# A relational graph layer on one core: five of ten edge tiles per part go through stage one as two fp32r parts with a pure one-hot

### Which function is being tuned?

```python
# x [6250, 256], weight [16, 256, 256], 206250 edges sorted by dst, all fp32
transformed = jnp.einsum('ni,rio->rno', h, weight)
msg = transformed[rel_type, src] * norm
out = jax.ops.segment_sum(msg, dst, num_segments=h.shape[0])
x = layernorm(x + out)          # over the 256 features, eps 1e-5
```

### Which lines change?

Rows 2 to 6 of every part (from block 1 on) take another way through stage one. ScalarE writes the gathered row times norm, rounded to fp32r, to `upper_rows`; VectorE subtracts it from the fp32 product and writes the remainder to `lower_rows`; the one-hot loses its multiplication by norm and is written as fp32r; TensorE multiplies both parts with it, two fp32r matmuls for each half in place of one plain fp32 matmul. The one-hot buffers become 7 for plain tiles and 5 for split ones, and there are 4 pairs of part buffers. VectorE makes the remainder of a tile four steps after its place in the order of the one-hots; ScalarE's part waits for the row to land.

```diff
-    RING = 11
-    WIDE_FROM, WIDE = 2, 17
+    RING, HOTS, SPLITS = 7, 5, 4
+    SPLIT_ROWS = (2, 3, 4, 5, 6)
+    LOWER_ROW_LAG = 4
...
+    is_split = [b > 0 and step.row % PT in SPLIT_ROWS for b, step in flat]
...
+        def split_left(eng, n):
+
+            if order_of[n] >= SPLITS:
+                eng.wait_ge(tiles_summed, signals(split_steps[order_of[n] - SPLITS]))
...
+            def lower_row(n):
+
+                if not 0 <= n < len(flat) or not is_split[n]:
+                    return
+                b, step = flat[n]
+                slot = order_of[n] % SPLITS
+                dve.wait_ge(upper_rows_made, order_of[n] + 1)
+                dve.scalar_tensor_tensor(out=lower_rows[:, slot, :], in0=rows[:, step.row, :],
+                                         scalar=meta[:, b % SLOTS, 3, step.row:step.row + 1],
+                                         in1=upper_rows[:, slot, :].bitcast(F32),
+                                         op0=ALU.mult, op1=ALU.subtract).then_inc(lower_rows_made, 1)
...
-                        dve.tensor_scalar(spread_at(n)[:, 0:width], iota[:, 0:width],
-                                          key[:, b % SLOTS, step.column:step.column + 1],
-                                          meta[:, b % SLOTS, 3, step.row:step.row + 1],
-                                          ALU.is_equal, ALU.mult).then_inc(spreads_made, 1)
+                        if is_split[n]:
+                            dve.tensor_scalar(spread_at(n)[:, 0:width], iota[:, 0:width],
+                                              key[:, b % SLOTS, step.column:step.column + 1], None,
+                                              ALU.is_equal).then_inc(spreads_made, 1)
+                        else:
...
+                    lower_row(n - LOWER_ROW_LAG)
...
+            def upper_row(n):
+
+                b, step = flat[n]
+                act.wait_ge(*arrival(b, step.row))
+                split_left(act, n)
+                act.activation(upper_rows[:, order_of[n] % SPLITS, :], rows[:, step.row, :], ACT.Copy,
+                               scale=meta[:, b % SLOTS, 3, step.row:step.row + 1]).then_inc(upper_rows_made, 1)
...
+                    if sums and is_split[start_of[b] + t]:
+                        upper_row(start_of[b] + t)
                     for part in evacuated_at.get(start_of[b] + t - EVAC_LAG, ()):
                         evacuate(part)
...
-                        if step.row not in arrived:
+                        if is_split[n]:
+                            pe.wait_ge(lower_rows_made, order_of[n] + 1)
+                        elif step.row not in arrived:
...
-                                ins = pe.matmul(
-                                    ps_a[:, g % OPEN, h, (begin - zero) * R:(stop - zero) * R],
-                                    rows[:, step.row, h * P:(h + 1) * P],
-                                    spread_at(n)[:, (begin - step.first) * R:(stop - step.first) * R],
-                                    start=opens[part] == n, stop=False, skip_group_check=True)
+                                left = ([half[:, order_of[n] % SPLITS, :] for half in (upper_rows, lower_rows)]
+                                        if is_split[n] else [rows[:, step.row, :]])
+                                for k, row in enumerate(left):
+                                    ins = pe.matmul(
+                                        ps_a[:, g % OPEN, h, (begin - zero) * R:(stop - zero) * R],
+                                        row[:, h * P:(h + 1) * P],
+                                        spread_at(n)[:, (begin - step.first) * R:(stop - step.first) * R],
+                                        start=opens[part] == n and k == 0, stop=False, skip_group_check=True)
```

More of the change, by code:

```diff
@@ L152, in build @@
     ends_before = [sum(1 for end in ends if end < n) for n in range(len(flat))]
[L154 to L160, removed]
+    is_split = [b > 0 and step.row % PT in SPLIT_ROWS for b, step in flat]
+    split_steps = [n for n in range(len(flat)) if is_split[n]]
+    plain_steps = [n for n in range(len(flat)) if not is_split[n]]
+    order_of = {n: k for steps in (split_steps, plain_steps) for k, n in enumerate(steps)}
+    last_user = [(split_steps[order_of[n] - HOTS] if order_of[n] >= HOTS else -1) if is_split[n] else
+                 (plain_steps[order_of[n] - RING] if order_of[n] >= RING else -1) for n in range(len(flat))]
+    hot_width = max((step.end - step.first) * R for n, (b, step) in enumerate(flat) if is_split[n])
+    hot_width = -(-hot_width // 16) * 16
     EVAC_LAG = 4
@@ L223, in build @@
         sample = sb("sample", [P, SC])
-        below = sb("below", [P, SC, BOUNDS])
         hit_row = sb("hit_row", [P, 2])
@@ L259, in build @@
         spread = sb("spread", [P, RING, WMAX])
+        hot = sb("hot", [P, HOTS, hot_width], F32R)
+        upper_rows = sb("upper_rows", [P, SPLITS, F], F32R)
+        lower_rows = sb("lower_rows", [P, SPLITS, F], F32R)
         xr = sb("xr", [P, F])
@@ L269, in build @@
         flag_i = sb("flag_i", [1, 1], I32)
-        w_raw = sb("w_raw", [P, 2, KH, F])
         w_parts = sbf("w_parts", [P, R, KH, 2, F], F32R)
         a_hi = sbf("a_hi", [P, 2, KH, R, SB], F32R)
-        a_lo = sbf("a_lo", [P, 2, KH, R, SB], F32R)
+        a_lo_even = sbf("a_lo_even", [P, KH, R, SB], F32R)
+        early = ExitStack()
+        below = early.enter_context(nc.sbuf_tensor("below", [P, SC, BOUNDS], F32))
+        w_raw = early.enter_context(nc.sbuf_tensor("w_raw", [P, 2, KH, F], F32))
+        early.close()
+        a_lo_odd = sbf("a_lo_odd", [P, KH, R, SB], F32R)
+        a_lo = (a_lo_even, a_lo_odd)
         fast.close()
@@ L312, in build @@
                                              for n in range(2 * SROW, 2 * SROW + 3 * BOUNDS, BOUNDS))
[L313 to L316, removed]
         def spread_at(n):
[L320 to L325, removed]
+            return hot[:, order_of[n] % HOTS, :] if is_split[n] else spread[:, order_of[n] % RING, :]
+        def split_left(eng, n):
+            if order_of[n] >= SPLITS:
+                eng.wait_ge(tiles_summed, signals(split_steps[order_of[n] - SPLITS]))
         hit_cmp = z_rows.rearrange("p n f -> p (n f)")[:, 0:2 * SROW].rearrange("p (q e) -> p q e", q=2)
@@ L406, in build @@
         a_lower_made = sem("a_lower_made")
+        upper_rows_made = sem("upper_rows_made")
+        lower_rows_made = sem("lower_rows_made")
         rows_in = [sem(f"rows_in{n}") for n in range(GROUPS * SURE // 2)]
@@ L756, in lower_part @@
                     at_g = slice(g * GN, g * GN + nodes)
-                    dve.tensor_tensor(a_lo[:, b % 2, h, :, at_g],
+                    dve.tensor_tensor(a_lo[b % 2][:, h, :, at_g],
                                       ps_a[:, g % OPEN, h, 0:nodes * R].rearrange("p (n r) -> p r n", r=R),
@@ L790, in tile_block @@
                             dve.wait_ge(tiles_summed, signals(last_user[n]))
-                        dve.tensor_scalar(spread_at(n)[:, 0:width], iota[:, 0:width],
-                                          key[:, b % SLOTS, step.column:step.column + 1],
-                                          meta[:, b % SLOTS, 3, step.row:step.row + 1],
-                                          ALU.is_equal, ALU.mult).then_inc(spreads_made, 1)
+                        if is_split[n]:
[3 more added lines that the diff above has]
+                        else:
+                            dve.tensor_scalar(spread_at(n)[:, 0:width], iota[:, 0:width],
+                                              key[:, b % SLOTS, step.column:step.column + 1],
+                                              meta[:, b % SLOTS, 3, step.row:step.row + 1],
+                                              ALU.is_equal, ALU.mult).then_inc(spreads_made, 1)
+                    lower_row(n - LOWER_ROW_LAG)
                     for part in evacuated_at.get(n - LOWER_LAG, ()):
@@ L948, in product @@
                           start=n == 0, stop=False, skip_group_check=True)
-                ins = pe.matmul(zk[:, 0:F], a_lo[:, ak, h, r, :], w_parts[:, r, h, 0, :],
+                ins = pe.matmul(zk[:, 0:F], a_lo[ak][:, h, r, :], w_parts[:, r, h, 0, :],
                                 start=False, stop=n == KH * R - 1, skip_group_check=True)
```

### Where does the old version spend its time?

How to read it: one execution, slowest core, us unless ns; L and a number is a source line. 1 busy time by engine, 2 the same in 40 slices (tenths; PEclk the granted TensorE clock), 3 DMA queues, 4 the chain that set the end, 5 groups by cost and what they waited for, 6 DMA issues and landing times. The chain is left out here.

```text
span 2054.2 us, 33329 instructions
## 1 busy us (share of the span) xinstructions
PE 1945.8 (95%) x11962; PEld 1815.5 (88%) x11962; DVE 1227.1 (60%) x3388; ACT 268.4 (13%) x557; POOL 1536.4 (75%) x1649
## 2 busy tenths in 40 slices
PE   5899999999999999999999999999999999999998
PEld 4899999899889888898899889898998888988887
DVE  5766666565656565656565656556565656565553
ACT  1211111111111111111111111111111111111110
POOL 7777777777777777777777777777777777777774
PEclk8999999999999999999999999999999999999999
DMA  6544434333433343434343434334333433343332
GB/s 207 146 114 118 114 113 118 113 114 113 117 112 114 113 118 113 115 112 118 113 114 112 117 113 115 112 113 118 113 114 113 118 113 114 112 117 114 112 111 73
DMA packets 107712, 238.97 MB, mean 116 GB/s; under 512 B 31226, under 2 KB 55642, under 8 KB 107482
## 3 DMA queue, kind: packets, MB, share of 16 engines
q0 software_dynamic: 77760, 212.43, 36.1%
q1 hardware_dynamic: 29342, 21.02, 3.5%
q10 hardware_dynamic: 440, 3.32, 0.4%
HBM read 230.23 MB, written 9.72 MB: 117 GB/s over the span
## 5 line engine op out<-in xcount | busy, mean ns | idle before, releaser
L560 POOL DMA_INDIRECT rows<-in_x,idx x1614 | 1528.3, 947 | 491.6 <-issue 356.4
L988 PE MATMUL ps_a<-spread,rows 128*128 128x96 f32 (+7 forms) x5700 | 1062.4, 320 | 73.5 <-DMA rows<-in_x,idx 27.1
L988 PEld LDWEIGHTS ps_a<-spread,rows 128*128 128x128 f32 x5700 | 873.0, 192 | 148.3 <-issue 45.9
L947 PE MATMUL ps_z<-w_parts,a_hi 128*128 128x512 f32 x1568 | 809.0, 517 | 1.0 <-DVE a_lo L757 1.0
L757 DVE TENSOR_TENSOR a_lo<-ps_a,a_hi 128x512 fp32r<-128x512 f32 x392 | 251.5, 683 | 729.8 <-ACT a_hi L862 729.8
L791 DVE TENSOR_SCALAR spread<-ps_i,key,meta 128x192 f32<-128x192 f32 (+8 forms) x1290 | 517.1, 462 | 4.5 <-PE ps_a L988 4.4
L949 PE MATMUL ps_z<-w_parts,a_lo 128*128 128x256 f32 x1568 | 439.8, 280 | 0.0
L862 ACT ACTIVATE a_hi<-ps_a 128x512 fp32r<-128x512 f32 x392 | 212.4, 594 | 1597.6 <-PE ps_a L988 1597.6
L947 PEld LDWEIGHTS ps_z<-w_parts,a_hi 128*128 128x128 f32 x1568 | 299.0, 191 | 5.0 <-DVE a_lo L757 1.1
L949 PEld LDWEIGHTS ps_z<-w_parts,a_lo 128*128 128x128 f32 x1568 | 299.1, 191 | 1.8
L988 PE MATMUL ps_a<-w_raw,rows 128*128 128x208 f32 (+7 forms) x1452 | 270.8, 317 | 11.4 <-DMA rows<-in_x,idx 8.0
(11 more groups left out here) (75 smaller groups left out, 247.9 us busy)
## 6 DMA issues: line engine op xcount, KB each, us to landing
rows<-in_x,idx POOLq DMA_INDIRECT x1614, 2.8
xr<-in_x SPq DMA_DIRECT2D x48, 128.0 KB
out<-z_rows SPq DMA_DIRECT2D x48, 128.0 KB
w_raw<-in_L_gnn_weight SPq DMA_DIRECT2D x16, 256.0 KB, 3.2
raw<-packed SPq DMA_DIRECT2D x192, 20.0 KB
packed<-in_src ACTq DMA_DIRECT2D x1, 805.7 KB, 6.5
packed<-in_dst ACTq DMA_DIRECT2D x1, 805.7 KB, 7.5
packed<-in_edge_type ACTq DMA_DIRECT2D x1, 805.7 KB, 9.7
```

Of the source, the lines that this page charges most:

```text
L560: pool.indirect_dma_start(rows[:, row, :], None, x, bass.IndirectOffsetOnAxis(ap=index, axis=0)).then_inc(arrived, 16)
L947: pe.matmul(zk, a_hi[:, ak, h, r, :], w_parts[:, r, h, :, :].rearrange("p a f -> p (a f)"), start=n == 0, stop=False, skip_group_check=True)
L988: ins = pe.matmul(ps_a[:, g % OPEN, h, (begin - zero) * R:(stop - zero) * R], rows[:, step.row, h * P:(h + 1) * P], spread_at(n)[:, (begin ...
```

### What were the times without the change?

| what | value |
|---|---|
| time, median of 3 | 2055.61 us |
| the profiled execution: its time, its span | 2055.9 us, 2054.2 us |
| TensorE matmul busy | 1945.8 us (95%), 11962 instructions |
| VectorE busy | 1227.1 us (60%) |
| ScalarE busy | 268.4 us (13%) |
| GpSimd busy | 1536.4 us (75%), of it the gathers 1528.3 us, x1614 |
| mean granted TensorE clock | 0.992 of full |

### What happened to the run time?

The edit cost 1.3% of the run time.

The changed kernel takes 2082.41 us (median of 6 runs, 2081.31 to 2086.62) against 2055.60 us: ratio 1.0133, 95% interval 1.012 to 1.0146. It is slower by some 27 us.

The account below looks back on a forecast made before the run. The prediction took GpSimd's unbroken row of gathers as the bound, 1614 x 1.25 = 2018 us, with the last starting at 2029.67 us. Only the tail would move, by 1 to 2 us less, giving 2054.0 us, range 2050 to 2062 us.

Parts of the forecast that it names:

- GpSimd sets the pace and TensorE's saving is off the path: GpSimd and TensorE: unbroken gathers fill 2018 us; nearly none of TensorE's 300 us saving lies on the path.
- a split tile saves 0.3 to 0.4 us of TensorE: TensorE, 240-column tile of about 0.97 us: splitting saves some 0.3 to 0.4 us if fp32r makes weight loads the limit.
- all tiles together save 300 us: TensorE, whole kernel: 960 split tiles save about 300 us of its work.
- VectorE gets some 390 us more and still has room: VectorE: 960 remainders, from a 0.41 us addition, add some 390 us to 1227 us, which still fits.
- the gathers stay at 0.95 us, 1614 x 1.25 us in one row: GpSimd: each gather takes 0.95 us with 0.30 us before it, so 1614 x 1.25 = 2018 us.
- the rival of the prediction: GpSimd: two-SBUF-operand remainders stretch gathers 0.06 us, every second of 960, adding 29 us, giving 2084 us; slower side 0.22.
- this side: Whole kernel: slower by over 0.2%, chance 0.22.
- the tail gives 1 to 2 us: Kernel end, after the last gather starts at 2029.67 us: TensorE's smaller backlog makes the sum 1 to 2 us less.

### Why was the prediction wrong?

The main cause: the new VectorE instruction that makes `lower_rows` (the remainder) reads two tensors from SBUF (`rows` and `upper_rows`), and a GpSimd gather that starts while enough of it is still to run is held: it ends 0.82 us after that instruction, up to 0.29 us late. The gathers are the kernel's pace, so each held gather moves the end: 235 of them lost 26.9 us, and the span grew by 27.2 us. With one of the two operands taken from PSUM, and everything else of the change in place, the kernel took 2060.2 us against 2060.0 us for the kernel before on the same chip, and the mean gather took 949 ns, where in the changed kernel it took 964 ns; with 958 spare instructions of the same shape added to the kernel before, and one buffer fewer for one-hots, it took 2133.2 us, with the mean gather at 994 ns.

- **That GpSimd sets the pace and TensorE's saving is off the path: right.** The gathers' busy time grew by 27.0 us and the span by 27.2 us, with the same 491.6 us of idle time around the gathers. With the stretch removed, the ratio to the kernel before was 1.000 (0.9991 to 1.001), so TensorE's shorter tiles bought nothing.
- **That a split tile saves 0.3 to 0.4 us of TensorE: right, at the low end.** A 224-column tile with its product started every 0.80 us after the change. In the trace of before, the first matmul of such a tile starts at 1000.19 us and that of the next tile at 1001.30 us, so it took 1.11 us. That all tiles together save 300 us is not shown: TensorE's busy time fell by 144 us, at a mean granted clock of 0.947 and not 0.992, and it now waits 238 us for the remainders.

```profile
1000.19 0.92 PE L988 MATMUL ps_a<-spread,rows 128*128 128x224 f32 x4
...
1001.30 0.97 PE L988 MATMUL ps_a<-spread,rows 128*128 128x240 f32 x4
```

- **That VectorE gets some 390 us more and still has room: right, the size a little low.** The 958 remainders took 458.8 us, 0.479 us each, and VectorE ended at 75% busy. Reckoning only whether the work fits was the gap: what mattered was which memory it reads while it runs.
- **That the gathers stay at 0.95 us, 1614 x 1.25 us in one row: this is the step that failed.** The sum of the prediction takes the gather's time as a constant and gives no reason; after the change the mean gather took 964 and not 947 ns, and 1614 of them 27.0 us more. Only the rival of the prediction lets gathers stretch, by at most 0.06 us, the distance from the median to the longest gather between 800 and 1600 us, 1006 ns. No VectorE instruction that reads two SBUF tensors takes 0.3 us or more in that stretch. Even so, its longest gather was itself a held one, as the rows below show: it starts 0.23 us into a 0.41 us instruction of VectorE and ends 0.82 us after that. So 0.06 us was what happened to be left of that instruction, and not the price of a collision. In the first blocks of the same trace, where VectorE splits the weights with two SBUF tensors, a gather took 1.38 us at 54.07 us, and the longest took 1.445 us.

```profile
1385.67 0.41 DVE L747 TENSOR_SCALAR z_rows<-z_rows,z_mv,z_rstd 128x256 f32<-128x256 f32 x1
1385.90 1.01 POOL L560 DMA_INDIRECT rows<-in_x,idx  x1 [0.30 <-issue]
```

- **That, in the rival, every second remainder costs 0.06 us, which gives 2084 us: named, nearly exact, and by luck.** Of 958 remainders not 480 but some 235 held a gather, and each lost 26.9 / 235 = 0.114 us, twice as much. The two errors cancel. A chance of 0.22 for this side was low for a kernel whose pace is one engine's unbroken row of instructions.
- **That the tail gives 1 to 2 us: mis-sized, at 0.3 us.** Counted from the start of the last gather, ScalarE's last evacuation began after 2036.42 - 2029.67 = 6.75 us before and after 2063.17 - 2056.72 = 6.45 us with the change, and the last block's first product followed 0.3 us earlier too. The end did not gain: the tail was 2054.2 - 2029.67 = 24.5 us and is 2081.4 - 2056.72 = 24.7 us, with the difference behind the last product.

```profile
2056.72 0.94 POOL L566 DMA_INDIRECT rows<-in_x,idx  x1 [0.30 <-issue]
...
2063.17 0.50 ACT L894 ACTIVATE a_hi<-ps_a 128x160 fp32r<-128x160 f32 x2 [0.72 <-PE ps_a L1027]
...
2064.12 0.50 PE L981 MATMUL ps_z<-w_parts,a_hi 128*128 128x512 f32 x1 [0.99 <-DVE a_lo_even L763]
```

The Trainium skill states the rule in SBUF — State Buffer, section "Who interferes with whom": VectorE's second SBUF input comes through a read interface shared with GpSimd, so such an instruction contends with a GpSimd instruction that reads SBUF. The traces agree for the gather, which takes its row numbers from `idx` in SBUF: behind a remainder with two SBUF operands it took up to 1235 ns, and beside one with an SBUF and a PSUM operand 949 ns. Why the instruction on `z_rows`, which reads one tensor and two columns of scalars from SBUF, held a gather too is open.

### What carries over to other kernels?

When one engine waits for no other and sets the pace, price a change first by what it does to that engine's single instruction, and only then by the work it saves elsewhere. Beside a GpSimd that gathers with row numbers from SBUF, as here, a VectorE instruction with two SBUF tensors is to be avoided or to take one of them from PSUM. No run has a kernel that does the latter and keeps the values of the lower part, and here it would only win back the loss. Making the remainder in two halves back to back made it worse: 2104.7 us, against 2060.0 us for the kernel before on the same chip. To learn what a collision costs, take the longest instructions of the pacing engine in the whole trace, not in the steady part alone, and read what ran on the other engines when they started.

### What was not expected of the hardware?

- A held gather ends a constant time after the VectorE instruction that holds it: 0.82 us in the middle, 0.815 to 0.826 us for nine in ten of the gathers over 970 ns. This holds in the changed kernel, in the kernel before with the spare instructions, and with the remainder in two halves, counted there from the end of the half that let the gather go. An undisturbed gather takes 0.946 us; an estimate from the two is that it needs what VectorE holds about 0.13 us after its start.
- The delay falls in a straight line with what is left of the instruction: in the changed kernel about 0.23 us where the gather starts 0.12 us into the 0.479 us, 0.11 us at 0.25 us, none from 0.36 us on.
- Two VectorE instructions of this kind back to back are often, not always, one for a waiting gather. Two halves of 0.345 us, together 0.60 us, made a gather up to 0.52 us longer; 60 gathers waited for both halves, and 38 ended 0.82 us after the first.
- The hold goes the other way too. The changed kernel's 958 remainders took 462 to 547 ns, with a median of 478; each of the eight that took 500 ns or more had a gather start 0.04 to 0.09 us into it, which itself took its usual 942 to 948 ns.
